# A gated attention and FP8 layer: the fp16 parts are split in rows and transposed by DMA instead of by TensorE

## What was changed

TensorE no longer transposes the dequantised tile or the dequantised weight. ScalarE copies the fp32 rows to fp16 rows `hi`, VectorE subtracts to fp16 rows `lo`, both 128x1024 in one instruction, and SyncE issues one transposing DMA of 256 KB for each of them, from SBUF to SBUF (`ht`, `lt`, and `wt` for the weight). PSUM buffer psX, now used for x alone, is one buffer of two banks and evicted in one instruction. `layer` takes high x high, high x low, low x high, in this order. SyncE's slots are all unrolled. The orders of all five engines are changed, the hand-written first part too: x is transposed and its statistics are taken two slots earlier relative to the layer's part of the slot, for instance.

```diff
+        hi = sb("hi", [P, R2, D], F16)
+        lo = sb("lo", [P, R2, D], F16)
-        psX = [psum(f"psX{h}", [P, KH, P], F32) for h in range(NH)]
+        psX = psum("psX", [P, KB, P], F32)
...
+        def turns(t):
+            return 16 * (t.group * (B // R2) + t.place // R2 + 1)
+
+        def wait_turned(eng, done, w_done, t):
+            if not t.static() or t.number() >= R2:
+                eng.wait_ge(done[t.place % R2], turns(t.plus(-R2)))
+            else:
+                eng.wait_ge(w_done[t.number()], 16 * OB // R2)
...
+            def turn_w_high(w):
+                sp.wait_ge(w_hi_done, w + 1)
+                sp.dma_start_transpose(wt[:, 0, :, w * P:(w + 1) * P], hi[:, w % 2, :]).then_inc(w_ht_turned[w % 2], 16)
+            def turn_w_low(w):
+                sp.wait_ge(w_lo_done, w + 1)
+                sp.dma_start_transpose(wt[:, 1, :, w * P:(w + 1) * P], lo[:, w % 2, :]).then_inc(w_lt_turned[w % 2], 16)
+            def turn_high(t):
+                r = t.place % R2
+                sp.wait_ge(hi_done, count(t))
+                wait_past(sp, ffn_ready, t.plus(-R2), NH)
+                sp.dma_start_transpose(ht[:, r], hi[:, r, :]).then_inc(ht_turned[r], 16)
+            def turn_low(t):
+                r = t.place % R2
+                sp.wait_ge(lo_done, count(t))
+                wait_past(sp, ffn_ready, t.plus(-R2), NH)
+                sp.dma_start_transpose(lt[:, r], lo[:, r, :]).then_inc(lt_turned[r], 16)
...
             def slot(k, live):                     # SyncE
+                if live(-2):
+                    turn_low(k.plus(-2))
+                if live(0):
+                    reload(k)
+                if live(-1):
+                    turn_high(k.plus(-1))
                 if live(-3):
                     store(k.plus(-3))
-                if live(0):
-                    reload(k)
-            slots(sp, slot)
+            fixed_slots(slot, LOOP0)
...
             def w_high(w):                         # ScalarE
-                for h in range(NH):
-                    act.wait_ge(w_ct_ready, w * NH + h + 1)
-                    act.activation(wt[:, 0, h * KH:(h + 1) * KH, w * P:(w + 1) * P], w_banks[h],
-                                   ACT.Copy).then_inc(w_hi_done, 1)
+                act.wait_ge(w_xd_done[w % 2], w // 2 + 1)
+                if w >= 2:
+                    act.wait_ge(w_ht_turned[w % 2], 16 * (w // 2))
+                    act.wait_ge(w_lo_done, w - 1)
+                act.activation(hi[:, w % 2, :], w_rows[:, w, :], ACT.Copy).then_inc(w_hi_done, 1)
...
             def high(t):
                 r = t.place % R2
-                wait_past(act, ffn_ready, t.plus(-R2), NH)
-                for h in range(NH):
-                    act.wait_ge(ct_ready, count(t, NH, h))
-                    act.activation(ht[:, r, h * KH:(h + 1) * KH, :], psX[h][:], ACT.Copy).then_inc(hi_done, 1)
+                act.wait_ge(xd_done, count(t))
+                wait_turned(act, ht_turned, w_ht_turned, t)
+                if t.static() and t.number() < R2:
+                    act.wait_ge(w_lo_done, OB)
+                act.activation(hi[:, r, :], xv[:, r, :], ACT.Copy).then_inc(hi_done, 1)
...
-            def w_turn(w):                         # TensorE
...
-            def turn_tile(t):
...
             def layer(t, h, part):
                 r = t.place % R2
                 if part == 0:
-                    if t.static() and t.number() == 0:
-                        pe.wait_ge(w_hi_done, OB * NH)
-                        pe.wait_ge(w_lo_done, OB * NH)
+                    if t.static() and t.number() == 0 and h == 0:
+                        for odd in range(2):
+                            pe.wait_ge(w_ht_turned[odd], 16 * OB // 2)
+                            pe.wait_ge(w_lt_turned[odd], 16 * OB // 2)
                     if h == 0:
-                        pe.wait_ge(hi_done, count(t, NH))
+                        pe.wait_ge(ht_turned[r], turns(t))
                     wait_past(pe, ob_done, t.plus(-1), NH, h)
-                if h == 0 and part == 1:
-                    pe.wait_ge(lo_done, count(t, NH))
-                rows, w = ((ht, 0), (lt, 0), (ht, 1))[part]
+                if h == 0 and part == 2:
+                    pe.wait_ge(lt_turned[r], turns(t))
+                rows, w = ((ht, 0), (ht, 1), (lt, 0))[part]
...
             def w_low(w):                          # VectorE
-                for h in range(NH):
-                    dve.wait_ge(w_hi_done, w * NH + h + 1)
-                    ks, cols = slice(h * KH, (h + 1) * KH), slice(w * P, (w + 1) * P)
-                    dve.tensor_tensor(wt[:, 1, ks, cols], w_banks[h], wt[:, 0, ks, cols],
-                                      ALU.subtract).then_inc(w_lo_done, 1)
+                dve.wait_ge(w_hi_done, w + 1)
+                if w >= 2:
+                    dve.wait_ge(w_lt_turned[w % 2], 16 * (w // 2))
+                dve.tensor_tensor(lo[:, w % 2, :], w_rows[:, w, :], hi[:, w % 2, :], ALU.subtract).then_inc(w_lo_done, 1)
...
             def low(t):
                 r = t.place % R2
-                for h in range(NH):
-                    dve.wait_ge(hi_done, count(t, NH, h))
-                    ks = slice(h * KH, (h + 1) * KH)
-                    dve.tensor_tensor(lt[:, r, ks, :], psX[h][:], ht[:, r, ks, :], ALU.subtract).then_inc(lo_done, 1)
+                dve.wait_ge(hi_done, count(t))
+                wait_turned(dve, lt_turned, w_lt_turned, t)
+                dve.tensor_tensor(lo[:, r, :], xv[:, r, :], hi[:, r, :], ALU.subtract).then_inc(lo_done, 1)
```

More of the change, by code:

```diff
@@ L223, in flamingo_block @@
         w_xd_done = [sem(f"w_xd_done{odd}") for odd in range(2)]
-        w_ct_ready = sem("w_ct_ready")
         w_hi_done = sem("w_hi_done")
         w_lo_done = sem("w_lo_done")
+        w_ht_turned = [sem(f"w_ht_turned{odd}") for odd in range(2)]
+        w_lt_turned = [sem(f"w_lt_turned{odd}") for odd in range(2)]
         x_loaded = [sem(f"x_loaded{r}") for r in range(R4)]
@@ L268, in flamingo_block @@
         xd_done = sem("xd_done")
-        ct_ready = sem("ct_ready")
+        ht_turned = [sem(f"ht_turned{r}") for r in range(R2)]
+        lt_turned = [sem(f"lt_turned{r}") for r in range(R2)]
         hi_done = sem("hi_done")
@@ L294, in flamingo_block, with fixed_slots @@
         LOOP0, LOOP1 = B, TILES - B
+        def fixed_slots(slot, begin):
+            for k in range(begin, LAST + 1):
+                slot(Tile(k // B, k % B, B), lambda d: 0 <= k + d < TILES)
         def slots(eng, slot):
@@ L300, in slots @@
                     slot(Tile(group, place, B), lambda d: True)
-            for k in range(LOOP1, LAST + 1):
-                slot(Tile(k // B, k % B, B), lambda d: 0 <= k + d < TILES)
+            fixed_slots(slot, LOOP1)
         def last_tile(t):
@@ L364, in reload @@
             def reload(t):
-                if t.static() and t.number() + R4 >= TILES:
+                if t.number() + R4 >= TILES:
                     return
@@ L381, in store @@
                                  x1[:, t.place, :]).then_inc(out_stored[t.place], 16)
+            turn_w_low(0)
+            turn_w_high(0)
+            turn_w_low(1)
+            turn_w_high(1)
+            turn_w_low(2)
+            turn_w_high(2)
+            turn_w_high(3)
+            turn_w_low(3)
             reload(first(0))
+            turn_w_high(4)
+            turn_w_low(4)
+            turn_w_high(5)
             reload(first(1))
+            turn_w_low(5)
+            turn_w_high(6)
+            turn_w_low(6)
+            turn_w_low(7)
+            turn_w_high(7)
+            turn_high(first(0))
+            turn_low(first(0))
+            turn_high(first(1))
+            turn_low(first(1))
             reload(first(2))
+            turn_high(first(2))
             store(first(0))
@@ L489, in _ @@
             w_add_magic(0)
+            w_add_magic(1)
             w_rounded(0)
[L491 removed]
             w_rounded(1)
@@ L497, in _ @@
             w_add_magic(3)
+            w_dequantise(2)
+            w_rounded(3)
             w_add_magic(4)
-            w_rounded(3)
-            w_dequantise(2)
+            rstd_x(first(1))
             w_rounded(4)
-            rstd_x(first(1))
-            w_dequantise(4)
             w_add_magic(5)
-            rstd_x1(first(0))
             rstd_x(first(2))
             w_add_magic(6)
+            rstd_x1(first(0))
+            w_dequantise(4)
             w_add_magic(7)
             w_rounded(6)
+            w_dequantise(6)
+            rstd_x1(first(1))
             w_rounded(7)
-            w_dequantise(6)
             add_magic(first(0))
             dequantise(first(0))
-            rstd_x1(first(1))
+            rstd_x(first(3))
             add_magic(first(1))
-            rstd_x(first(3))
             dequantise(first(1))
+            rstd_x(first(4))
             rstd_x1(first(2))
+            rstd_x(first(5))
             add_magic(first(2))
-            rstd_x(first(4))
```

(160 more changed lines are left out.)

92 lines of the change are left out of this document (38 added, 54 removed).

## The program it belongs to

```python
def _layernorm(x, axis=-1, eps=1e-05): ...            # no gain, no bias

def _L0_xattn_ref(token_states, set_states, desc_router, W_q, b_q, token_to_sets):
    q = jnp.einsum('bsd,ed->bse', token_states, W_q) + b_q
    scores = jnp.einsum('bse,ne->bsn', q, desc_router) * scale        # 64 sets
    scores = jnp.where(mask[None, :, :], scores, neg_inf)             # mask from token_to_sets
    topk_vals, topk_idx = jax.lax.top_k(scores, 2)
    weights = jax.nn.softmax(scores of the two, axis=-1)
    return jnp.einsum('bsn,bnd->bsd', weights, set_states)

def _L0_ffn_ref(x, weight):
    xd = _per_token_dequant(x.reshape(-1, IN))    # fp8 e4m3 rounding, one scale per 128 columns
    wd = _per_block_dequant(weight)               # fp8 e4m3 rounding, one scale per 128x128 block
    return jnp.matmul(xd, wd.T).astype(jnp.bfloat16)

x = x + jnp.tanh(g_xattn[0]) * _L0_xattn_ref(_layernorm(x), ctx, desc_router, W_q, b_q, itok)
x = x + jnp.tanh(g_ffn[0]) * _L0_ffn_ref(_layernorm(x), weight)
```

## Baseline

| | kernel before |
|---|---|
| median of 3 runs | 555.25 us |
| the profiled execution | 555.67 us, span 553.7 us |
| mean granted TensorE clock | 0.955 |
| TensorE busy | 508.6 us (92%) |
| VectorE, ScalarE, GpSimd busy | 402.2 (73%), 347.9 (63%), 297.2 us (54%) |
| stretch 150 to 300 us: TensorE, VectorE, ScalarE, GpSimd busy | 150.00, 112.51, 100.62, 77.03 us |
| the same stretch: granted clock, DMA share | 1.00, 0.21 |
| stretch 40 to 80 us: TensorE, VectorE busy | 21.89, 33.26 us of 40, clock 0.67 |
| chain that ended last | TensorE 83%, VectorE 5%, ScalarE 4%, GpSimd 4%, DMA 1% |

### Profiler output for the unedited kernel

How to read it: one execution, slowest core, us unless ns; L and a number is a source line. 1 busy time by engine, 2 the same in 40 slices (tenths; PEclk the granted TensorE clock), 3 DMA queues, 4 the chain that set the end, 5 groups by cost and what they waited for, 6 DMA issues and landing times.

```text
span 553.7 us, 9227 instructions
## 1 busy us (share of the span) xinstructions
PE 508.6 (92%) x2900; PEld 277.9 (50%) x2900; DVE 402.2 (73%) x970; ACT 347.9 (63%) x790; POOL 297.2 (54%) x196
## 2 busy tenths in 40 slices
PE   0778457999999999999999999999999999999997
PEld 0366324555555555555555555555555555555543
DVE  5787986777777777777777777777777777778541
ACT  0665957567666666666666666666666666666641
POOL 6568572355555555554455555545555555555541
PEclk9976666999999999999999999999999999999999
DMA  8950010122211111222222222222222211100012
GB/s 296 393 167 29 11 38 0 41 76 76 78 66 62 60 58 58 76 76 76 76 76 76 76 76 76 76 76 76 76 76 76 71 56 62 67 19 31 39 46 106
DMA packets 13302, 43.50 MB, mean 79 GB/s; under 512 B 2332, under 2 KB 2340, under 8 KB 13284
## 3 DMA queue, kind: packets, MB, share of 16 engines
q1 hardware_dynamic: 12144, 43.00, 22.1%
q10 hardware_dynamic: 1140, 0.28, 0.3%
HBM read 26.50 MB, written 16.78 MB: 78 GB/s over the span
## 4 chain that ended last, share of the span: by engine, by line
PE 83%; DVE 5%; ACT 4%; POOL 4%; issue 2%; DMA 1%; SPq 0%; DVEq 0%; ACTq 0%; POOLq 0%
PE psF L917 57%; PE psX L762 10%; PE psM L891 6%; PE psG L862 6%; PE psS L872 1%; PE psF L840 1%; DMA w_rows<-in_L_ffn_weight 1%; POOL qb L324 1%; POOL xv L460 1%; ACT w_rows L557 1%; ACT w_rows L544 1%; ACT xv L544 1%; POOL xv L466 1%; PE psM L880 1%; DVE w_amax L1023 1%
## 5 line engine op out<-in xcount | busy, mean ns | idle before, releaser
L917 PE MATMUL psF<-wt,late 128*128 128x512 f16 x1536 | 346.7, 380 | 0.8 <-ACT late L622 0.8
L917 PEld LDWEIGHTS psF<-wt,late 128*128 128x128 f16 x1536 | 150.4, 98 | 166.5 <-issue 4.5
L460 POOL TENSOR_TENSOR xv<-xv,ec 128x1024 f32<-128x1024 f32 x32 | 75.5, 2359 | 161.4 <-DVE ec L1199 161.4
L544 ACT ACTIVATE xv<-xv,up 128x128 f32<-128x128 f32 x256 | 78.0, 394 | 2.0 <-DVE up L1187 2.0
L466 POOL TENSOR_TENSOR xv<-qb,down 128x1024 f32<-128x1024 bf16 x32 | 60.7, 1898 | 30.2 <-DVE qb L1209 30.2
L473 POOL TENSOR_TENSOR late<-late 128x1024 f32<-128x1024 f32 x31 | 73.2, 2361 | 2.5 <-ACT late L638 2.5
L628 ACT ACTIVATE ob<-psF,pow 128x512 bf16<-128x512 f32 x64 | 43.5, 680 | 47.0 <-PE psF L917 47.0
L574 ACT ACTIVATE xt<-psX 128x512 f32<-128x512 f32 x64 | 35.1, 596 | 44.7 <-PE psX L762 44.7
L1173 DVE TENSOR_REDUCE acmax<-xv 128x8 f32<-128x1024 f32 x32 | 39.0, 1218 | 29.8 <-ACT xv L602 29.8
L1196 DVE TENSOR_SCALAR ec<-xv 128x1024 int32<-128x1024 int32 x32 | 22.2, 694 | 45.4 <-ACT xv L544 45.4
L622 ACT ACTIVATE late<-psX 128x512 f16<-128x512 f32 x64 | 34.8, 594 | 28.8 <-PE psX L762 28.8
(11 more groups left out here) (98 smaller groups left out, 578.7 us busy)
## 6 DMA issues: line engine op xcount, KB each, us to landing
xs<-in_x SPq DMA_DIRECT2D x32, 512.0 KB, 3.9
out_x<-late SPq DMA_DIRECT2D x31, 512.0 KB, 2.9
w_rows<-in_L_ffn_weight SPq DMA_DIRECT2D x8, 512.0 KB, 11.9
late<-in_L_xattn_W_q SPq DMA_DIRECT2D x4, 1024.0 KB, 13.3
sets<-in_ctx SPq DMA_DIRECT2D x2, 512.0 KB, 18.0
out_x<-late SPq DMA_DIRECT2D x2, 256.0 KB, 2.0
r_rows<-in_L_xattn_desc_router ACTq DMA_DIRECT2D x1, 256.0 KB, 7.2
tok_i<-in_itok_Sx ACTq DMA_DIRECT2D x1, 16.0 KB, 4.2
```

The costliest lines, as they stand in the source:

```text
L460: pool.tensor_tensor(xv[:, r, :], xv[:, r, :], ec[:, r, :].bitcast(F32), ALU.add).then_inc(t_done, 1)
L544: ins = act.activation(dst[:, fs], src[:, fs], ACT.Copy, scale=cols[:, f:f + 1])
L917: mm = pe.matmul(psF[h][:], rows[:, r, k, :], wt[:, w, k, h * HALF:(h + 1) * HALF], start=(part == 0 and k == 0), stop=(part == 2 and k == ...
```

## Timing with the edit

Run time went down by 3.6%.

The changed kernel takes 533.47 us (median of 4 runs, 532.08 to 533.69), against 553.56 us for the kernel before on the same chip: a ratio of 0.9639 with a 95% interval of 0.9583 to 0.9694. By the medians 20.1 us are gone.

The account below looks back on a forecast made before the run. The prediction took TensorE to be the bound from about 95 us; 555.25 us less 29 for the tiles' transposes, less 2 at the start, plus 3 at the end gave 527 us, with a range of 513 to 550 us.

Parts of the forecast that it names:

- The bound: Long stretch, from about 95 us: TensorE is the bound, with no idle time between 150 and 500 us.
- the main term: Each tile's transposes on TensorE, wholly on the path: 1.04 us per tile, 33 us over 32 tiles, counted as 29.
- The DMA term: SyncE's DMA queue per tile: two transposing DMAs of 4 to 6 us, a load and a store fit in 13.5 us.
- The start: Before the layer begins at 93.3 us: transposes of 1.94 and 1.72 us give way to DMA landings, 2 us gained.
- The end: Ahead of the last layer: a transpose of 1.09 us gives way to a row copy and DMA landing, about 3 us more.
- The sum: Whole kernel: 555.25 - 29 - 2 + 3 = 527 us.
- The case for a slower kernel that the prediction named: SyncE's queue: transposing DMAs over 7 us need 17 or more us per tile; about 650 us at 17.5; slower: 0.18.

## Looking back

### Why the prediction was mostly right, and where it was not

**The bound and the main term were right.** The forecast was that TensorE, without idle time in the long stretch, would lose the 8 transposes of each tile, 1.04 us busy, counted as 29 us in all. It still had no idle time from 150 to 450 us, and VectorE was busy for 80% of that stretch where the forecast had 81%. From the first layer matmul to the end the kernel lost 28.4 us (460.4 to 432.1 us). In the order of time a group costs 0.87 us, and 31 of the 32 lay behind the first layer matmul: 27.0 us. With x transposed twice in the changed kernel the tile went from 13.75 to 14.62 us and the time to 557.09 us. This is the main cause of the measured outcome: the kernel is faster by the TensorE time that went away, 0.87 us a tile.

The agreement of 29 and 28.4 us is in part luck. Tile by tile the long stretch gave only 0.81 us (14.56 to 13.75), since the new order of TensorE's groups costs 0.06 us more, mostly at x's transposes (0.96 us to the next start against 0.87): 20.3 us over the 25 tiles from 122 to 486 us in the kernel before. The first two tiles gave 3.3 us and the rest to the end 4.8. Some of that is work moved and not removed: two tiles' transposes of x and one tile's scores stood behind the first layer matmul before and stand ahead of it now.

**The DMA term was right in its outcome, its size too high.** The forecast was 4 to 6 us for a transposing DMA, and that two of them, a load and a store fit in 13.5 us. Its own figures do not fit one after another: 8 to 12 us with 3.9 and 2.0 make 13.9 to 17.9 us, and a tile's store is one of 512 KB, which took 2.9 us, not 2.0. Measured, a transposing DMA lands in 3.1 us, and landings overlap: with every one issued twice the kernel took 533.88 us. On this the Trainium skill, page "Advanced Engine Details and Errata", section "X-Bar Transpose (TRN2)", says that transposing DMAs are as fast as regular ones. The traces do not agree: 3.1 us to landing against 2.0 us for a plain store of 256 KB (to HBM, at the kernel's end), and 1.24 against 0.33 us in SyncE's queue for the issue. Per byte they also keep the DMA engines longer: the doubled ones added 0.21 of share for 38 GB/s, while in the kernel before plain DMAs moved 74 GB/s at a share of 0.21.

**The start was wrong, in sign too.** The forecast was 2 us gained: two transposes of 1.94 and 1.72 us leave the chain, and the landings that come in their place cost less. The layer starts 5.0 us later (98.23 against 93.26). The step that failed is the price of the landings: the first tile's high part has nothing to hide behind, so that its landing of 3.3 us or more stands whole in front of the layer.

With the transposes by DMA but the old orders the layer started at 96.76 us, and at 96.86 us when the weights alone were turned by TensorE again. So 3.5 of the 5.0 us come without the new orders. In the second of these runs most of it is the tile's own path: from the end of the last weight's transposes to the first layer matmul it was 5.15 us (91.71 to 96.86), against 2.49 us in the kernel before (90.77 to 93.26). In the first the path runs through VectorE's slower subtractions of the weights (2.91 and 2.39 us) and a weight's landing (3.22 us), and ends at the same time.

The other 1.5 us come with the new orders. There the first tile's landing took 4.2 us, from 93.39 to 97.6 us, and TensorE, at a clock of about half, had scores and mixing in its order up to 98.23 us. The scores are those of a later tile, so part of this delay is work moved ahead and given back behind it. No run took the 1.5 us apart.

**The end was over-priced.** The forecast was 3 us more. From GpSimd's last product to the end of the span it was 17.2 us (536.47 to 553.7) and is 18.8 us (511.51 to 530.3): 1.6 us more. The landing ended at 515.67 us, and TensorE was busy with the layer of the tile before up to the last tile's start at 515.72 us. The 1.6 us are part of the 28.4 us above.

**The sum.** -28.4 and +5.0 give the 23.4 us between the spans. In the forecast's own terms the removed work gave 30.0 us and not 29, the end cost 1.6 and not 3, and the start cost 5.0 where 2 were to be gained. The first two make up 2.4 us of the 7.0 us that the start was off, so a part of the nearness of 527 us is errors that cancel. The forecast was 6.5 us below the median; the terms leave 4.6 us, and the rest is that the profiled execution after is faster than its median (532.08 against 533.47 us) and small differences before.

**What the prediction did not see: the landing is free only by the orders.** It said that a tile's high part has the whole layer of the tile before to land in. That holds in the kernel as changed: the copy begins at 307.80 us, SyncE issues at 308.88, 3.1 us later it has landed, and TensorE takes that tile at about 316.6. It does not follow from the DMAs. With them, but with the orders of the kernel before, the kernel took 628.15 us, 13% more than before any change: copy and landing were in a ring with TensorE. The high copy stood behind the eviction of the tile before, which waited for TensorE, which then waited for the landing: 15.9 us round. With that eviction alone moved behind the copy the kernel took 562.06 us; with the copy moved to the front of ScalarE's order instead, 610.39 us, as the chain from a tile's centring to its copy (13.9 us) then held up the next tile's centring. So the new orders gain nothing by themselves: with them, and x transposed twice, the kernel took 557.09 us, no less than before the change (552.70 us on that chip). They are what lets the removed work count. The smaller parts of the change (the single buffer psX, the order of the three products, SyncE's order) were not run alone. The case for a slower kernel that the prediction named, landings over 7 us that fill the queue, was the wrong danger; the one at hand was a landing of 3 us in the wrong place of an order.

### What to carry to other kernels

Price work taken off a bound engine by the distance to the next group's start, not by its busy time: 0.87 and not 1.04 us here. When a step moves to a slower-landing path (a DMA in place of a matmul), look in each engine's order for rings: write down engine A's step, what stands behind it in B's order, the landing, and A's next step. If the trip is longer than the busy time of the bound engine, the ring is the tile's time, and moving a single step may be worth more than the change itself. The first tile of a pipeline has no earlier tile to hide a landing behind: here the start got 5.0 us later.

### What the runs showed of the hardware

A transposing DMA from SBUF to SBUF of 128x1024 fp16 lands in 3.1 us and holds SyncE's queue for 1.24 us. With all of a tile's issued twice the median landing was 3.2 to 3.3 us, at a DMA share of 0.63. Single ones took longer, 4.2 us for the first tile's.

GpSimd's additions of 128x1024 fp32 for the weights took 2.42 us on average in the kernel before and 2.82 us in the changed one, single ones up to 3.33 us. VectorE's subtraction for the low part took 1.63 us on average beside the weights and 1.22 us in the long stretch. With the weights split from PSUM again the additions were back at 2.42 us. The Trainium skill, page "SBUF — State Buffer", section "SBUF: two separate sides", states that a VectorE instruction with two inputs in SBUF contends with a GpSimd instruction that reads SBUF, and that the loser waits. The trace agrees: the old subtraction had one input in PSUM, the new one has both in SBUF. What it cost is open: the layer started at the same time with the weights split either way (96.76 and 96.86 us), but the slow instructions stand in the chain of waits of the first and not of the second.

In the kernel with the DMA transposes and the old orders TensorE was idle for 2.01 us per tile, and the mean granted clock from 300 to 450 us was 0.92: 16 matmuls took 5.31 us in one tile and 3.62 us in the next. With 0.63 us of idle time per tile, ScalarE's eviction of the layer having been moved behind the copy, the clock was 1.00. The length of the idle time alone does not tell the clock: with the copy first in ScalarE's order there were waits of 2.21 and 2.71 us before a tile, at a mean clock of 0.98.
